# Rotary embedding without a permutation matmul: products across partitions on VectorE

### What does this kernel compute?

```python
def _apply_rope(x, cos, sin):
    x1, x2 = (x[..., :half], x[..., half:])
    return jnp.concatenate([x1 * cos - x2 * sin, x1 * sin + x2 * cos], axis=-1)
q = _apply_rope((x @ Wq) heads, cos, sin)
k = _apply_rope((x @ Wk) heads, cos, sin)
weights = softmax(q k^T / sqrt(128) + alibi, causal)
out = (weights @ v) @ Wo
```

### What was edited?

The permutation matrix JROT, its load, its matmuls (K and Q) and their semaphores are gone. VectorE forms the sine products from the SBUF copy, in two halves of 64 partitions, each written to the other half; the sine table carries the sign. K units go through three PSUM banks (4 to 6), not two. A Q unit has four parts, not five. In a step of the attention loop, the parts up to the next unit's first part stand ahead of the weighted values as before; that first part and what follows it stand behind them. The next unit's first part and the output transposes wait for the copy (q_raw) rather than for the sine product. VectorE makes a step's copy first, then evicts a transposed output, normalises a finished head, and last forms the products of the unit.

```diff
-            "SIN2_K": _f32(np.vstack([sink, sink])),
+            "SIN2_K": _f32(np.vstack([sink, -sink])),
...
-            if u >= 2:
-                te.wait_ge(k_raw, u - 1)
+            if u >= 3:
+                te.wait_ge(k_raw, u - 2)
...
-                ins = nc.tensor.matmul(BANK[4 + u % 2], WK[:, kv, hh, :],
+                ins = nc.tensor.matmul(BANK[4 + u % 3], WK[:, kv, hh, :],
...
-        def k_rotate(u):
...
-            nc.tensor.matmul(BANK[6], JROT, RAW[:, (u % 2) * 512:(u % 2) * 512 + 512],
-                             start=True, stop=True).then_inc(k_rot, 1)
...
         def q_part(k):
-            n, part = k // 5, k % 5
+            n, part = k // 4, k % 4
...
                 if n >= 1:
-                    te.wait_ge(q_sin, n)
...
+                    te.wait_ge(q_raw, n)
...
-            else:
-                te.wait_ge(q_raw, n + 1)
-                nc.tensor.matmul(QBANK, JROT, RAW[:, c * 512:c * 512 + 512],
-                                 start=True, stop=True).then_inc(q_rot, 1)
...
-            te.wait_ge(q_sin, 2 * NH if i >= OT_TAIL else Q_UNTIL[min(OT_STEP[i], NT - 1)] // 5)
+            nq = 2 * NH if i >= OT_TAIL else Q_UNTIL[min(OT_STEP[i], NT - 1)] // 4
+            te.wait_ge(q_raw, nq)
...
         for t in range(NT + 2):
             if t < NT:
                 scores(t)
-                for k in range(Q_UNTIL[t - 1] if t else 10, Q_UNTIL[t]):
-                    if k % 5 == 0 and OT_BEFORE[k] >= 1:
-                        te.wait_ge(ot_done, OT_BEFORE[k])
+                parts = range(Q_UNTIL[t - 1] if t else 8, Q_UNTIL[t])
+                first = next((k for k in parts if k % 4 == 0), Q_UNTIL[t])
+                for k in range(parts.start, first):
                     q_part(k)
             if t >= 2:
                 weighted_values(t - 2)
+            if t < NT:
+                for k in range(first, parts.stop):
+                    if k % 4 == 0 and OT_BEFORE[k] >= 1:
+                        te.wait_ge(ot_done, OT_BEFORE[k])
+                    q_part(k)
             if t in OT_AT:
                 turn_output(OT_AT[t])
...
+        def q_rope(n):
             i, c = n // 2, n % 2
...
+            ve.tensor_tensor(out=QCOS, in0=raw, in1=COS2K[:, cols], op=ALU.mult).then_inc(q_cos, 1)
+            ve.tensor_tensor(out=QSIN[0:64, :], in0=raw[64:128, :], in1=SIN2K[64:128, cols],
+                             op=ALU.mult).then_inc(q_sin, 1)
+            ve.tensor_tensor(out=QSIN[64:128, :], in0=raw[0:64, :], in1=SIN2K[0:64, cols],
+                             op=ALU.mult).then_inc(q_sin, 1)
...
+            ve.tensor_tensor(out=QT[i % NQT][:, cols], in0=QCOS, in1=QSIN, op=ALU.add).then_inc(q_done, 1)
...
+            for n in units[-1:]:
+                q_raw_copy(n)
+            if t in OT_AT:
+                output_turned(OT_AT[t])
             if t >= 2 and t - 1 in T0:
                 normalise(T0.index(t - 1) - 1)
-            if t in OT_AT:
-                output_turned(OT_AT[t])
+            for n in units[-1:]:
+                q_rope(n)
```

More of the change, by code:

```diff
@@ L81, in stage_host @@
         "Sg8": gmask,
-        "JROT": np.block([[np.zeros((64, 64), np.float32), np.eye(64, dtype=np.float32)],
-                          [-np.eye(64, dtype=np.float32), np.zeros((64, 64), np.float32)]]).astype(BF),
     }
@@ L128, in _q_parts_until @@
 def _q_parts_until():
-    marks = [(T0[i] - 3, 10 * (i + 1)) for i in range(1, NH)]
-    until, at = [], 10.0
+    marks = [(T0[i] - 3, 8 * (i + 1)) for i in range(1, NH)]
+    until, at = [], 8.0
     for t in range(NT):
         rates = [(need - at) / (m - t + 1) for m, need in marks if m >= t]
-        at = min(at + max(rates + [0.0]), 10.0 * min(TILES[t][0] + NQT, NH))
+        at = min(at + max(rates + [0.0]), 8.0 * min(TILES[t][0] + NQT, NH))
         until.append(int(at + 0.999))
@@ L148, in _ot_after @@
         parts = Q_UNTIL[min(t, NT - 1)]
-        if nxt < NH and t >= T0[nxt + 1] + 3 and parts % 5 == 0:
+        if nxt < NH and t >= T0[nxt + 1] + 3 and parts % 4 == 0:
             after[t] = nxt
@@ L156 @@
 OT_STEP = {i: t for t, i in OT_AT.items()}
-OT_BEFORE = [sum(1 for t in OT_AT if Q_UNTIL[min(t, NT - 1)] <= k) for k in range(160)]
+OT_BEFORE = [sum(1 for t in OT_AT if Q_UNTIL[min(t, NT - 1)] <= k) for k in range(128)]
 def build():
@@ L179, in build @@
     din("IDN_BF", (128, 128), BF16); din("oth0_valid", (128, 1), F32)
-    din("JROT", (128, 128), BF16)
     out = nc.dram_tensor("out", [TOWN, D], F32, kind="ExternalOutput").ap()
@@ L251, in build @@
     SOFTG = bfv(softg_off, 1024)
-    JROT = bfv(cst(256), 128)
+    cst(256)
     IDNF = f32v(cst(512), 128)
@@ L313, in build @@
     v_mm = sem("v_mm"); v_done = sem("v_done"); v_ones = sem("v_ones"); v_ready = sem("v_ready")
-    k_mm = sem("k_mm"); k_raw = sem("k_raw"); k_rot = sem("k_rot")
+    k_mm = sem("k_mm"); k_raw = sem("k_raw")
     k_cos = sem("k_cos"); k_sin = sem("k_sin"); k_done = sem("k_done")
-    q_mm = sem("q_mm"); q_raw = sem("q_raw"); q_rot = sem("q_rot")
+    q_mm = sem("q_mm"); q_raw = sem("q_raw")
     q_cos = sem("q_cos"); q_sin = sem("q_sin"); q_done = sem("q_done")
@@ L337, in build @@
     down_mm = sem("down_mm"); y_add = sem("y_add")
-    CONSTS = [(JROT, dr["JROT"]),
-              (OTH0, dr["oth0_valid"]), (IDNF, dr["IDN_F32"]),
+    CONSTS = [(OTH0, dr["oth0_valid"]), (IDNF, dr["IDN_F32"]),
               (ONESROW[0:1, :], dr["ones_row"]),
@@ L478, in k_unit @@
             ins.then_inc(k_mm, 1)
-        def k_rotate(u):
-            te.wait_ge(k_raw, u + 1)
-            if u == 0:
-                te.wait_ge(const_ld, NCONST)
-            else:
-                te.wait_ge(k_sin, u)
-            nc.tensor.matmul(BANK[6], JROT, RAW[:, (u % 2) * 512:(u % 2) * 512 + 512],
-                             start=True, stop=True).then_inc(k_rot, 1)
         def q_part(k):
-            n, part = k // 5, k % 5
+            n, part = k // 4, k % 4
             i, c = n // 2, n % 2
@@ L494, in q_part @@
                 if n >= 1:
-                    te.wait_ge(q_sin, n)
[L496 to L504, removed]
-                te.wait_ge(q_raw, n + 1)
-                nc.tensor.matmul(QBANK, JROT, RAW[:, c * 512:c * 512 + 512],
-                                 start=True, stop=True).then_inc(q_rot, 1)
+                    te.wait_ge(q_raw, n)
+            for hh in range(4 * part, 4 * part + 4):
+                ins = nc.tensor.matmul(
+                    QBANK, WSL[i % 2][:, hh * 128:(hh + 1) * 128],
+                    XLN[:, hh * 2048 + c * 512: hh * 2048 + c * 512 + 512],
+                    start=(hh == 0), stop=(hh == 15))
+            if part == 3:
+                ins.then_inc(q_mm, 1)
         def scores(t):
@@ L554, in tensor_program @@
                 v_tile(s - 3)
-            if 5 <= s < 20:
-                k_rotate(s - 5)
             if 4 <= s < 20:
@@ L560, in tensor_program @@
                 x_transpose(s)
-        for k in range(4):
+        for k in range(8):
             q_part(k)
[L563 to L566, removed]
+        te.wait_ge(const_ld, NCONST)
+        te.wait_ge(k_done, 16)
         te.wait_ge(v_ready, 1)
@@ L751, in x_stats, with k_rope @@
                              op0=ALU.mult).then_inc(x_neg, 1)
-        def k_rope_first(u):
-            c = u // 4
+        def k_rope(u):
+            c, kv = u // 4, u % 4
             raw = RAW[:, (u % 2) * 512:(u % 2) * 512 + 512]
+            cols = slice(c * 512, c * 512 + 512)
             ve.wait_ge(k_mm, u + 1)
             if u >= 2:
-                ve.wait_ge(k_rot, u - 1)
                 ve.wait_ge(k_cos, u - 1)
-            ve.tensor_copy(out=raw, in_=BANK[4 + u % 2]).then_inc(k_raw, 1)
+                ve.wait_ge(k_sin, 2 * u - 2)
+            ve.tensor_copy(out=raw, in_=BANK[4 + u % 3]).then_inc(k_raw, 1)
             ve.wait_ge(k_raw, u + 1)
@@ L763, in k_rope_first @@
                 ve.wait_ge(k_done, u)
[L764 to L770, removed]
+            ve.tensor_tensor(out=QCOS, in0=raw, in1=COS2K[:, cols], op=ALU.mult).then_inc(k_cos, 1)
+            ve.tensor_tensor(out=QSIN[0:64, :], in0=raw[64:128, :], in1=SIN2K[64:128, cols],
+                             op=ALU.mult).then_inc(k_sin, 1)
+            ve.tensor_tensor(out=QSIN[64:128, :], in0=raw[0:64, :], in1=SIN2K[0:64, cols],
                              op=ALU.mult).then_inc(k_sin, 1)
             ve.wait_ge(k_cos, u + 1)
-            ve.wait_ge(k_sin, u + 1)
+            ve.wait_ge(k_sin, 2 * u + 2)
             ve.tensor_tensor(out=KT[:, kv * 2048 + c * 512:kv * 2048 + c * 512 + 512], in0=QCOS, in1=QSIN,
@@ L783, in vector_program @@
             if s >= 5:
-                k_rope_first(s - 5)
+                k_rope(s - 5)
             if s + 3 < 16:
                 x_stats(s + 3)
-            if s >= 5:
-                k_rope_second(s - 5)
         ve.wait_ge(v_done, 16)
@@ L792, in vector_program @@
                          op0=ALU.mult).then_inc(v_ready, 1)
-        def q_rope(k):
```

(51 more changed lines are left out.)

### Where does the old version spend its time?

How to read it: one execution, slowest core, us unless ns; L and a number is a source line. 1 busy time by engine, 2 the same in 40 slices (tenths; PEclk the granted TensorE clock), 3 DMA queues, 4 the chain that set the end, 5 groups by cost and what they waited for, 6 DMA issues and landing times.

```text
span 2573.7 us, 32155 instructions; the slowest of 8 cores (2564.2 to 2573.7 us)
## 1 busy us (share of the span) xinstructions
PE 2432.7 (95%) x13172; PEld 1187.6 (46%) x13172; DVE 750.7 (29%) x1117; ACT 368.9 (14%) x466; POOL 81.9 (3%) x159
## 2 busy tenths in 40 slices
PE   3898888898699999999999999999999999999999
PEld 2445556545534444444444444444444444444444
DVE  3633433335531240142125013311511240142013
ACT  4524445303300000000000000000000000000000
POOL 0000000000000000000000000000000000000000
PEclk9999999999899999999999999999999999999999
DMA  9401111451264334434433543444344434434415
GB/s 224 149 9 34 26 34 27 100 134 38 40 112 82 72 68 82 77 67 78 82 66 68 96 77 63 82 82 70 77 75 77 73 71 82 71 73 78 79 40 155
DMA packets 35423, 198.96 MB, mean 77 GB/s; under 512 B 4754, under 2 KB 5010, under 8 KB 17042
## 3 DMA queue, kind: packets, MB, share of 16 engines
q0 software_dynamic: 21440, 160.44, 34.5%
q1 hardware_dynamic: 13842, 36.48, 4.4%
HBM read 348.95 MB, written 8.39 MB: 139 GB/s over the span
## 4 chain that ended last, share of the span: by engine, by line
PE 88%; DVE 5%; DMA 3%; issue 3%; ACT 1%; DVEq 0%; SPq 0%; ACTq 0%
PE PS L707 47%; PE PS L725 23%; PE PS L498 4%; PE PS L607 3%; DMA AR<-x_perm 3%; PE PS L475 2%; PE PS L463 2%; PE PS L536 2%; PE PS L524 2%; PE PS L683 1%; DVE AR L811 1%; DVE AR L803 1%; DVE AR L1004 1%; PE PS L621 1%; PE PS L452 0%
## 5 line engine op out<-in xcount | busy, mean ns | idle before, releaser
L707 PE MATMUL PS<-AR 128*128 128x512 bf16 x5632 | 1219.4, 379 | 0.8 <-DVE AR L1004 0.8
L707 PEld LDWEIGHTS PS<-AR 128*128 128x128 bf16 x5632 | 550.7, 98 | 666.6 <-issue 4.7
L725 PE MATMUL PS<-AR 128*128 128x512 bf16 x2816 | 620.1, 379 | 3.5 <-DVE AR L1017 3.5
L1017 DVE TENSOR_TENSOR AR<-PS,AR 128x1024 bf16<-128x1024 f32 x88 | 107.8, 1225 | 1106.4 <-ACT AR L1152 1106.4
L725 PEld LDWEIGHTS PS<-AR 128*128 128x128 bf16 x2816 | 271.0, 98 | 337.8 <-issue 19.9
L1152 ACT ACTIVATE AR<-PS 128x1024 bf16<-128x1024 f32 x88 | 90.0, 1023 | 1671.7 <-PE PS L707 1671.7
L1029 DVE SCALAR_TENSOR_TENSOR AR<-PS,AR 128x512 f32<-128x512 f32 x256 | 191.7, 749 | 310.9 <-PE PS L725 310.9
L1087 ACT ACTIVATE AR<-PS,AR 128x896 bf16<-128x896 f32 (+7 forms) x196 | 149.3, 784 | 167.4 <-PE PS L524 160.2
L1004 DVE TENSOR_TENSOR AR<-PS,AR 128x1024 bf16<-128x1024 f32 x128 | 150.2, 1215 | 6.4 <-PE PS L683 6.4
L498 PE MATMUL PS<-AR 128*128 128x512 bf16 x512 | 133.5, 386 | 15.2 <-DVE AR L839 7.6
L607 PE MATMUL PS<-AR 128*128 128x512 bf16 x512 | 117.0, 391 | 3.3 <-DVE AR L867 2.2
(11 more groups left out here) (91 smaller groups left out, 735.5 us busy)
## 6 DMA issues: line engine op xcount, KB each, us to landing
AR<-wgu POOLq DMA_DIRECT2D x88, 1024.0 KB, 8.1
AR<-wdn POOLq DMA_DIRECT2D x32, 1408.0 KB, 9.9
AR<-x_perm SPq DMA_DIRECT2D x16, 1024.0 KB, 11.8
AR<-Wq POOLq DMA_DIRECT2D x16, 512.0 KB, 6.1
AR<-Wo POOLq DMA_DIRECT2D x4, 2048.0 KB, 17.0
AR<-x_perm SPq DMA_DIRECT2D x32, 256.0 KB, 3.4
out<-AR SPq DMA_DIRECT2D x32, 256.0 KB, 2.5
AR<-Wv POOLq DMA_DIRECT2D x2, 1024.0 KB, 20.2
```

What stands on the lines that cost most here:

```text
L707: ins = nc.tensor.matmul(ps[:, tc * 512:(tc + 1) * 512], GU[n % 3][:, w, hh, :], XG[:, hh * 1024 + tc * 512: hh * 1024 + tc * 512 + 512], ...
L725: ins = nc.tensor.matmul(BANK[4 + k % 4], APR[:, it * 1024 + tt * 128: it * 1024 + tt * 128 + 128], DN[m % 2][:, it, :], start=(it == 0), ...
L1017: ve.tensor_tensor(out=APR[:, cols], in0=psU, in1=APR[:, cols], op=ALU.mult).then_inc(apr_done, 1)
```

### What were the times without the change?

| | |
|---|---|
| time, median of 3 (range) | 2573.64 us (2573.44 to 2573.68) |
| profiled execution: time / span of its slowest core | 2575.37 us / 2573.7 us |
| TensorE busy | 2432.7 us (95%) |
| VectorE busy | 750.7 us (29%) |
| ScalarE busy | 368.9 us (14%) |
| TensorE busy, 100 to 150 us | 50.0 of 50 us |
| TensorE busy, 205 to 250 us | 38.9 of 45 us |
| TensorE busy, 250 to 500 us in steps of 50 | 42.1, 43.2, 42.4, 43.8, 41.5 us |

### What did the forecast say?

TensorE's order was taken to set the time from 60 to 180 and 205 to about 510 us. Savings of 20.9 + 10 + 10 + 4, less 5, 2 and 3, gave about 35 us: 2539 us, range 2527 to 2555.

### Did it help?

Change in run time: -0.61%.

The changed kernel took 2557.80 us (median of three runs, 2555.18 to 2559.53) against 2573.44 us before: a ratio of 0.9939, 95% interval 0.9922 to 0.9956, about 16 us less. The profiled execution took 2555.18 us; its eight cores spanned 2548.0 to 2553.4 us, median 2550.3, against 2567.3 before.

The account below looks back on a forecast made before the run.

Parts of the forecast that it names:

- the permutation matmuls and their waits: Q units: removing 32 permutation matmuls saves 13.5 us of waiting for VectorE's copy and 7.4 us of TensorE slots.
- my sum: All terms, 20.9 + 10 + 10 + 4 - 5 - 2 - 3, about 35 us saved, so 2539 us.
- the K stage: K units: 8.1 us of waiting and 3.7 us for 16 permutation matmuls go, of which 10 us were counted.
- the part order: Q unit's first part waits for the copy, behind the weighted values: some 10 us of 6.6 and 7.6 us go.
- the transposes: Output transposes: their 10.5 us wait shrinks by only 4 us, now waiting for the copy with few matmuls between.
- VectorE gets one product more per unit: Rotation on VectorE: one more operation per unit, all after its last matmul; 5 us taken back for waiting scores.
- The chain from copy to sum: VectorE, start of copy to end of sum in a unit: five operations make 3.8 us, against 3.0 us before.
- The first scores: Where a unit ends three short tiles before its head starts, scores will wait: 5 us taken back.
- The half-height products: VectorE's two half-height products: each estimated at the full 0.69 us, still running 512 elements along a partition.
- the strongest way to the other side: Partition-shifted products several times slower than 0.69 us, VectorE holding up units, normalisation and scores: about 2600 us; slower overall 0.04.
- ScalarE: Exponentials exposed once TensorE runs tighter: 3 us taken back.

### Why was the prediction half right?

**The main cause.** I forecast 2539 us (2527 to 2555), 35 us less than before; it took 2557.8, 16 us less and above the range. The V and K stage gave 13.75 us and the stretch up to the first scores 2.95; the attention loop, from which I expected most, gave 1.1 (289.4 to 288.3 us). There the permutation matmuls and their waits went as forecast, but TensorE began to wait for VectorE's queue in two other places: weighted values for the normalisation of the head that had ended (1.0 us in the loop before, 12.5 after), and a head's first scores for the end of a Q unit's rotation (0.6 before, 10.2 after). With the rotary products held back behind the normalisation the loop took 275.25 us; with late units asked for three steps earlier as well, 270.1. So 18.2 us of the missing gain was a matter of order and timing, VectorE's above all, with the same operations on every engine. Held back alone, the products brought the last scores 31.6 us ahead of the kernel before; with both edits it was 35.8. That this is near the 35 us of my sum is in part luck: the units asked for earlier were not in it, and its terms for the K stage, the part order and the transposes were off to both sides, as told below.

**The step that failed.** "VectorE gets one product more per unit" was priced as a delay of the head's own scores (5 us) and nothing else. That is the term that failed: the wait of the weighted values for the normalisation stood in the sum at nothing, and it rose by 11.5 us. The chain from copy to sum I had right: 3.8 us forecast, 3.85 measured. What I left out is what else stands in VectorE's queue. Before, the rotation was in two pieces, with the matmul between them; now five operations stand in one block. At one head's end the normalisation could have started at 352.7 us and started at 356.2, right behind the block, and TensorE waited 3.90 us. The Trainium skill, PSUM — Partial Sum Buffer, section "Engine vs sequencer instructions", says that VectorE's queue is a strict FIFO; the trace agrees, by these 3.5 us. VectorE was busy for 134.6 of the loop's 288.2 us, so throughput isn't the trouble: it is a matter of which operation stands first. The sum also took every wait for its own length and left out the clock: TensorE was at 1.2 GHz for 14.4 us of the loop rather than 3.4, an estimated 5.5 us lost at half speed. In core 3, each fall of the clock within the loop began in one of the three longest waits (3.90, 2.90 and 2.51 us) or about 1 us behind it.

**The first scores.** I took back 5 us for units that end three short tiles before their head; it was 9.6 us in the loop (0.6 to 10.2), in the last five heads, up to 2.9 us each. The mechanism was right and the size was half. Asking for these units earlier and doing nothing else brought no gain (288.15 us): the first scores' wait fell to 1.0 us, but that of the weighted values rose from 12.5 to 18.6, since more units then ended where a head did, and TensorE was at 1.2 GHz for 20.5 us of the loop.

**The part order.** I counted 10 us for two things: a unit's first part waits for the copy and not for the sine product, and it stands behind the weighted values. With that order alone undone the loop took 295.05 us, so the order is worth 6.75. The waits before the Q matmuls in the loop were 13.2 us before, 13.1 with the order undone and 8.6 after, so the order took off all that went; no gain from the earlier signal shows in them. Right in direction, a third too large. It also means that the rest of the change, without that order, made the loop 5.65 us slower.

**The output transposes.** I expected 4 us from their waiting for the copy rather than the sine product. They waited 10.5 us for the sine product before and 10.5 for the copy after: before, weighted values of two tiles, the scores of one and the permutation matmul stood between the last Q matmul and the transposes, after only the weighted values of one tile.

**The K stage.** I counted 10 us, from 8.1 us of waiting and 3.7 us of matmuls; it gave 13.75. With the matmuls kept, but one step later in TensorE's order, the stage gave 10.15 us, so the matmuls are about 3.6 and the wait is the rest. It wasn't 16 small round trips, as I had read the group's total, but mostly one wait: 6.96 of 8.1 us in core 3, 5.1 to 7.0 us in the eight cores. TensorE waited for a copy that stood behind statistics that waited 10.95 us for a tile of x. Behind the wait the granted clock was 0.77 (77.3 to 83 us), and 15 matmuls took 4.51 us, against 3.62 us for 16 in other units: this is a part of what the stage gave beyond the 11.8 us of waiting and matmuls.

**The half-height products.** They took 0.69 us each, as estimated, so the strongest way to the other side, slow shifts between partitions, didn't happen. The Trainium skill, VectorE: DVE Perf Modes, section "The TRN2 errata — SBUF-src ops pay a fixed extra latency per instruction", gives (N+151)/0.96 ns for a float32 two-tensor addition, 691 ns at 512 elements; the trace agrees within 1%, with means of 687 and 685 ns for the two products at 64 partitions and 687 for the one at 128 (one of the two inputs is bf16 here).

**ScalarE.** I took back 3 us for exposed exponentials; those waits were 1.7 us before and 0.8 after.

What stays open: the 13 us before the output transposes, which no run touched; what the third PSUM bank for the K units is worth; why the busy time of TensorE changes by somewhat more than its clock explains; and how the time of the slowest core follows the last few us, where the intervals of whole times are wider than the difference.

### What carries over to other kernels?

When work moves from a bottleneck engine to one that idles, price the receiving engine's queue and not its busy share: list what stands behind the new operations in program order, and put what the bottleneck waits for first. If an edit moves a wait rather than removing it, try it together with the edit that clears the place it moved to: here 0 and 13 us apart became 18 together. Split a group's idle total into its single waits before taking it for a cost per instruction; one 7 us wait wants another remedy than sixteen short ones.

### What did the runs show of the hardware?

A product on VectorE that reads partitions 64 to 127 and writes 0 to 63 takes 0.69 us for 512 elements, no longer than one in place and no shorter for half the height. It has a small price at its start: each of the shifted products started 0.72 us after the operation ahead of it, 0.03 us behind its end (64 of 64 of the Q units in one core), while the sine product of the kernel before, which shifts nothing, started 0.61 us after the cosine product, 0.08 us ahead of its end (27 of 27 that had no wait between).

Waits cost TensorE more than their length. These are two stretches behind the 3.90 us wait that ended at 357.18 us, core 3 of the changed kernel (stretch, length, busy time and count of PE, PEld, DVE, ACT and POOL, granted clock, DMA share, GB/s):

```profile
357.20:360.00 2.80, 2.80 (x13) 1.18 (x14) 0.63 (x2) 0.00 (x0) 0.00 (x0) 0.50 0.03 6
360.20:364.00 3.80, 3.80 (x53) 3.09 (x52) 0.00 (x0) 2.03 (x3) 0.00 (x0) 1.00 0.00 0
```

The granted clock was 0.50 of full speed, 1.2 GHz, and then 1.00, 2.4 GHz; the four Q matmuls right behind the wait took 1.86 us and the next four 1.03. Over the loop the same matmuls kept TensorE busy for 243.6 us with those waits and 239.25 us without most of them, so 9.4 us less waiting (12.5 to 3.1) made the loop 13 us shorter.
